# Graph attention with residual layer norm: the third unit's row scale after both last absolute maxima and the last copy of V

**Profile.** How to read it: one execution, slowest core, us unless ns; L and a number is a source line. 1 busy time by engine, 2 the same in 40 slices (tenths; PEclk the granted TensorE clock), 3 DMA queues, 4 the chain that set the end, 5 groups by cost and what they waited for, 6 DMA issues and landing times.

```text
span 650.6 us, 19007 instructions
## 1 busy us (share of the span) xinstructions
PE 608.5 (94%) x5856; PEld 530.3 (82%) x5856; DVE 530.8 (82%) x2555; ACT 470.9 (72%) x1874; POOL 366.3 (56%) x390
## 2 busy tenths in 40 slices
PE   5969999999999999999999999999999999999982
PEld 3757889889888887988888788988978888898882
DVE  5865798878978887897888879788897988789786
ACT  2768688777877877688687858877786787768770
POOL 2265473664737467473755747366574746647342
PEclk9969999999999999999999999999999999999997
DMA  7210031220313113031310403121031311301112
GB/s 267 81 49 18 3 114 51 79 83 0 113 48 113 48 32 129 0 113 48 113 48 3 147 11 113 48 97 64 0 113 48 113 48 41 120 0 50 49 50 97
DMA packets 29862, 44.97 MB, mean 69 GB/s; under 512 B 1168, under 2 KB 27536, under 8 KB 29840
## 3 DMA queue, kind: packets, MB, share of 16 engines
q1 hardware_dynamic: 29840, 44.70, 19.9%
HBM read 32.11 MB, written 12.58 MB: 69 GB/s over the span
## 4 chain that ended last, share of the span: by engine, by line
PE 80%; ACT 7%; DVE 7%; issue 4%; DMA 2%; POOL 0%; ACTq 0%; POOLq 0%; DVEq 0%
PE ps_proj L531 30%; PE ps_proj L540 12%; PE ps_proj L550 11%; PE ps_scores L572 10%; PE ps_scores L563 8%; PE ps_oT L584 7%; ACT probs L277 3%; ACT probs_T L293 3%; DVE neg_logits L373 1%; DVE v L405 1%; DMA w_raw<-in_wvT 1%; DVE y L435 1%; DVE abs_max L381 1%; DMA w_raw<-in_wkT 1%; DMA out<-y 1%
## 5 line engine op out<-in xcount | busy, mean ns | idle before, releaser
L277 ACT ACTIVATE probs<-neg_logits,neg_max 128x128 f32<-128x128 f32 x768 | 299.9, 402 | 133.7 <-DVE neg_max L373 133.7
L233 POOL TENSOR_TENSOR probs<-probs,row_scale 128x512 f32<-128x512 f32 x192 | 202.1, 1053 | 263.2 <-DVE row_scale L391 260.2
L373 DVE CUSTOM_DVE_ANT_0 neg_logits<-ps_scores,neg_adj 128x128 f32<-128x128 f32 x768 | 165.5, 286 | 2.2 <-PE ps_scores L563 2.1
L277 ACT ACTIVATION_READ_ACCUMULATOR probs<-neg_logits,neg_max 128x1 f32 x768 | 152.7, 199 | 0.0
L381 DVE TENSOR_REDUCE abs_max<-neg_logits 128x4 f32<-128x512 f32 x192 | 130.3, 678 | 0.0
L293 ACT COPY probs_T<-ps_scores 128x512 f32<-128x512 f32 x192 | 98.7, 599 | 10.5 <-PE ps_scores L572 10.4
L572 PE MATMUL ps_scores<-ident,probs 128*128 128x128 f32 x768 | 94.6, 277 | 5.4 <-DVE neg_max L373 3.6
L572 PEld LDWEIGHTS ps_scores<-ident,probs 128*128 128x128 f32 x768 | 86.9, 143 | 13.7 <-issue 6.9
L387 DVE RECIPROCAL inv_sum<-exp_sum 128x4 f32<-128x4 f32 x192 | 32.7, 170 | 43.8 <-ACT probs L277 43.4
L550 PE MATMUL ps_proj<-wo_hi,oT_hi 128*128 128x384 f32 x189 | 65.6, 347 | 2.8 <-DVE oT_lo L396 2.8
L584 PE MATMUL ps_oT<-probs_T,v 128*32 128x128 f32 x1536 | 52.0, 276 | 14.6 <-DVE v L405 13.2
(11 more groups left out here) (59 smaller groups left out, 1026.0 us busy)
## 6 DMA issues: line engine op xcount, KB each, us to landing
x_rows<-in_x SPq DMA_DIRECT2D x16, 768.0 KB, 4.5
xT_raw<-in_xT SPq DMA_DIRECT2D x15, 768.0 KB, 5.5
out<-y SPq DMA_DIRECT2D x15, 768.0 KB, 3.6
adj_raw<-in_adj SPq DMA_DIRECT2D x16, 256.0 KB, 3.6
xT_raw<-in_xT SPq DMA_DIRECT2D x3, 256.0 KB, 4.3
out<-y SPq DMA_DIRECT2D x2, 384.0 KB, 2.5
w_raw<-in_wkT SPq DMA_DIRECT2D x1, 576.0 KB, 4.0
w_raw<-in_wqT SPq DMA_DIRECT2D x1, 576.0 KB, 6.4
```

The lines of the kernel that those rows point to most:

```text
L233: nc.gpsimd.tensor_tensor(e, e, row_scale[:, u % E_RING].unsqueeze(2).to_broadcast([P, HC, N]), ALU.mult).then_inc(probs_scaled, 1)
L277: last = nc.scalar.activation(probs[:, r, h], neg_logits[:, u % A_RING, h], ACT.Exp, scale=-1.0, bias=neg_max[:, r, h:h + 1], accum_out=ex ...
L373: last = nc.vector.tensor_tensor_reduce(out=neg_logits[:, u % A_RING, h], in0=ps_scores[h][:, b * N:(b + 1) * N], in1=neg_adj[:, b], scale ...
```

**Old kernel.**

| | before |
|---|---|
| median of 3 runs | 651.85 us (651.08 to 652.98) |
| profiled execution, own time | 652.67 us |
| its span in the trace | 650.6 us |
| TensorE busy | 608.5 us, 94% |
| VectorE busy | 530.8 us, 82% |
| ScalarE busy | 470.9 us, 72% |
| GpSimd busy | 366.3 us, 56% |
| share of TensorE in the chain that ended last | 80% |
| granted TensorE clock, mean | 0.986 |

**Computes.**

```python
q = (x @ Wq.T).reshape(B, N, 12, 32)
k = (x @ Wk.T).reshape(B, N, 12, 32)
v = (x @ Wv.T + bv).reshape(B, N, 12, 32)
a = einsum('bnhd,bmhd->bhnm', q, k) * 384 ** -0.5 + adj[:, None]
a = where(all(a == 0, axis=-1)[..., None], -inf, a)     # a row of zeros gives a row of zeros
a = nan_to_num(softmax(a, axis=-1))
o = einsum('bhnm,bmhd->bnhd', a, v).reshape(B, N, 384)
y = x + o @ Wo.T + bo
out = (y - mean(y)) / sqrt(var(y) + 1e-5)
```

**Patch.** In each step the row scale of the third unit (a reciprocal of the row sums and a multiplication, which wait for the unit's exponentials) moves behind the absolute maximum of the fourth unit, behind step 2's means and variances, and behind step 1's last copy of V. It stays ahead of the rounding of the next group's input. No instruction is added or removed.

```diff
                     if cur:
                         absolute_max(g, GB * s + 2)
-                        scale_of_rows(g, GB * s + 2)
                         absolute_max(g, GB * s + 3)
                     if prev and cur and s == 2:
                         for b in range(GB):
                             mean_and_variance(g - 1, b)
                         var_plus_eps(g - 1, 0, GB, var_eps_done)
                     if cur and s == 1:
                         v_copy(g, 3, prev)
+                    if cur:
+                        scale_of_rows(g, GB * s + 2)
                     if nxt and cur and s == 1:
                         for kc in range(NC):
                             round_xT(g + 1, kc)
```

**After the run.** Change in run time: -2.1%.

| | before | after |
|---|---|---|
| median of 6 runs | 652.33 us (651.08 to 653.01) | 638.40 us (637.76 to 639.00) |
| ratio after to before | | 0.9785, 95% interval 0.9773 to 0.9797 |
| span in the trace | 650.6 us | 637.0 us |
| TensorE busy | 608.5 us, 94% | 608.9 us, 96% |
| VectorE busy | 530.8 us, 82% | 567.0 us, 89% |

The kernel is 13.9 us faster. TensorE works as long as before, so what went is its idle time. In the numbering of after TensorE's lines stand one further on: L584 is L585, L572 is L573.

What follows compares the result with a forecast made beforehand. TensorE, busy 94% of the span, was taken to bound the kernel. Of its 13.2 us of waits for the fourth copy of V, 12.9 us were taken off: 651.85 - 12.9 = 639.0 us, between 637.0 and 643.0 us.

Steps and rivals of the forecast that it cites:

- The wait that goes: End of step 1, each group: TensorE's whole 0.83 us wait for VectorE's fourth copy of V should go.
- another wait stands right behind: A second limit right behind TensorE's wait for the copy of V loses half the gain, giving 645 us; no separate chance.
- The sum: Whole kernel: 13.2 us of TensorE waits go, perhaps slightly less at the first group: 651.85 - 12.9 = 639.0 us.
- The step that missed: Steps 0 and 2: third row scale 0.7 and 1.3 us later costs nothing, as GpSimd has some 4 us in hand.
- VectorE idling 1.00 us at the next step 0: VectorE idles 1.00 us for the scores at the next step 0, so it can follow an earlier TensorE.
- the next group's input being rounded earlier: Step 1: row scale follows at about 346.05, hardly later than before, and the next group's input is rounded earlier; no gain given.
- The way to a slower kernel: GpSimd, given step 2's third unit late, delays transposes about 1 us per group beyond the gain: 655 us; slower by over 0.3%: 0.03.

**Why the prediction was right, and where one step missed.**

**The main cause.** TensorE is the engine that sets the time (busy 94% of the span before, 96% after), and at the end of step 1 of every group it stood still until VectorE had copied the fourth product V: 13.2 us in 14 waits, and 1.4 us more in two gaps with no releaser named. The copy was late because two things stood ahead of it on VectorE: the third unit's row scale, which first waits 1.03 us for ScalarE's exponentials, and behind that the fourth absolute maximum of 0.69 us. The change takes the row scale out of its way; the absolute maximum then runs in what was the wait, the copy is in time, 0.7 us of these waits are left, and the kernel went from 652.33 to 638.40 us, 13.9 us less. Four runs show it from different sides:

- With the new order in step 1 alone the kernel took 637.23 us (ratio 0.9767, 0.9740 to 0.9793); in steps 0 and 2 alone 653.85 us (1.0014, 1.0000 to 1.0028), with TensorE's 13.2 us of waits still there.
- With only the copy of V moved ahead of the row scale, and the fourth absolute maximum left where it was, it took 637.72 us (0.9775, 0.9750 to 0.9799).
- With only the copy moved, ahead of the fourth absolute maximum but still behind the row scale, it came 0.62 us earlier than before, TensorE's gap was 0.22 us instead of 0.83 us and the time 641.38 us (0.9825, 0.9801 to 0.9849). VectorE waited for the exponentials as long as before (43.6 us against 43.4 us), so most of the gain needs no shorter wait of VectorE, only an earlier copy.

**The wait that goes.** The prediction read a gap of 0.83 us a group and a copy that would end 0.6 us before TensorE needs it. After, it ended at 338.27 and TensorE's product started at 338.93, which is 0.66 us. That was right. It gave 645 us for the case that another wait stands right behind and takes half the gain; none did, and that was right too.

**The sum.** It took 12.9 us off 651.85 us and came to 639.0 us. It left out the two gaps put down to "issue" (1.4 us), which stand at the same product and went with the same change, and it left 0.3 us for the first group, where 0.7 of 2.3 us stayed. 13.2 - 0.7 + 1.4 = 13.9 us, so the sum was 1.0 us short. Half of that was made up by chance: its starting point, the median of three runs, was 0.5 us below the 652.33 us of six.

**The step that missed.** The prediction said of steps 0 and 2, where the third row scale comes later, that GpSimd has some 4 us in hand, "so nothing is paid there". In the steady loop TensorE indeed never waits for it: from the end of step 2's last multiplication on GpSimd (362.98 in the trace of before, 355.27 in that of after) to the start of the transposes that read it (367.06 and 358.61) it was 4.1 us, and is 3.3 us. But two things are paid. In the last group the transposes follow on the scaled units at once, there are no 4 us, and TensorE's waits for GpSimd there are 1.04 and 0.48 us where there was one of 0.76 us. These are the rows of after in the timeline of TensorE (idle time before, and what ended it, in brackets):

```profile
617.33 0.65 PE L573 MATMUL ps_scores<-ident,probs 128*128 128x128 f32 x4 [1.04 <-POOL probs L233]
618.46 0.66 PE L573 MATMUL ps_scores<-ident,probs 128*128 128x128 f32 x4 [0.48 <-POOL probs L233]
```

With the new order in step 1 alone it is again one wait of 0.76 us, and with the new order in steps 0 and 2 alone the waits are 1.05 and 0.48 us. So these 0.76 us, once in a run, belong to the moves in steps 0 and 2, and by their place, at the end of the last step 2, to that in step 2. The medians with step 1 alone and with all three steps (637.23 and 638.40 us) stand that way round, but their intervals overlap, and TensorE's waits come to 17.0 us in both traces, as 0.6 us fewer fell near the start with all three; the runs don't show that the 1.2 us between the medians is this wait.

The second is paid in VectorE's slack. The third and fourth row scale now follow one another, so the fourth starts as GpSimd works on the third unit, and takes 1.02 us instead of 0.16 us (353.14 in the trace of after). The prediction counted on VectorE idling 1.00 us at the next step 0; it was 0.26 us. TensorE did not feel it, but three quarters of the reserve that the argument leaned on were gone. With the change in step 1 alone VectorE's idle time at that instruction was 31.3 us in all, as before (30.7 us), and 18.0 us with the whole change.

In step 1 the prediction also counted on the next group's input being rounded earlier. The three roundings start 0.99 us earlier against the end of TensorE's last projection, but they take 1.94 us instead of 1.09 us beside GpSimd and so end only 0.14 us earlier.

**The way to a slower kernel** that the prediction named was GpSimd holding up the transposes by 1 us in each group (655 us). It does so in the last group alone, by 0.76 us more than before. The moves in steps 0 and 2 by themselves (653.85 us) cost between nothing and 0.28%.

**What to carry to other kernels.**

Ask of each instruction that waits on an in-order engine what stands behind it that the bounding engine needs soonest, and put that ahead of the wait: here one instruction of 0.55 us a group, moved by itself, brought the whole gain (ratio 0.9775, with all the moves 0.9785), and the moves in steps 0 and 2 none. It need not always pass the wait: moved only past the 0.69 us instruction behind the wait, it brought most of the gain (0.9825). Idle time that an off-path engine loses elsewhere (VectorE's wait for exponentials in steps 0 and 2) is no gain. After such a move, look at what now runs side by side, and at the last group of the pipeline, where the distance between producer and consumer is shorter than in the steady loop.

**What the runs showed of the hardware.**

VectorE's busy time rose by 36 us, from 530.8 to 567.0 us, with the same 2555 instructions. Two groups hold it: the row scales with 24.7 us more and the roundings with 12.8 us more. Before (busy us, mean ns of one, idle before):

```profile
L391 DVE SCALAR_TENSOR_TENSOR row_scale<-abs_max,inv_sum 128x4 f32<-128x4 f32 x192 | 36.6, 191 | 6.6
...
L412 DVE CAST xT_hi<-xT_raw 128x512 fp32r<-128x512 f32 x45 | 16.3, 419 | 0.0
```

and after:

```profile
L391 DVE SCALAR_TENSOR_TENSOR row_scale<-abs_max,inv_sum 128x4 f32<-128x4 f32 x192 | 61.3, 319 | 6.6
...
L412 DVE CAST xT_hi<-xT_raw 128x512 fp32r<-128x512 f32 x45 | 29.1, 702 | 0.1
```

The runs part the two: with the new order in steps 0 and 2 alone the row scales took 61.1 us and the roundings 16.3 us; in step 1 alone 36.7 and 29.1 us. The long ones lie beside GpSimd. This is after, at the end of a step 2 (timeline):

```profile
353.10 1.04 POOL L233 TENSOR_TENSOR probs<-probs,row_scale 128x512 f32<-128x512 f32 x1 [1.66 <-DVE row_scale L391]
...
353.14 1.02 DVE L391 SCALAR_TENSOR_TENSOR row_scale<-abs_max,inv_sum 128x4 f32<-128x4 f32 x1
```

GpSimd's multiplication ends at 354.14 and the row scale, started 0.04 us behind it, at 354.16. A step later a row scale of 0.98 us ended at 360.17, as GpSimd's bias sum of 359.15 to 360.15 did. At the end of step 1 the three roundings took 1.94 us beside a multiplication of GpSimd that took 1.26 instead of 1.04 us; before, they started 0.11 us before GpSimd's one ended, and took 1.09 us. One of the three after lasted from 338.98 to 340.25, where the median of all roundings is 0.43 us, and GpSimd's multiplication ended at 339.97.

The Trainium skill, page "SBUF — State Buffer", section "Who interferes with whom", says that an instruction of VectorE with two inputs in SBUF contends with one of GpSimd that reads SBUF, that casts can run in a two-port mode that contends with GpSimd too, and that the one that issues first then blocks the other until it is done. The ends at 354.14 and 354.16 agree with that. No run here takes GpSimd's instruction away, so this cause is read from the overlap and from which order brings it, and not isolated.

For reading a profile it means that a busy time is free of the waits for semaphores, but, by this reading, not of such a blocking by another engine: VectorE at 89% carries out the same instructions on the same shapes as it did at 82%.
